# Negating each expert's weights on GpSimd in four parts, with one adding transfer behind each part

**Trace summary.** The page is one execution under the profiler, slowest core; times in us unless marked ns, Lnnn a source line. Parts: engine busy times, 40 slices in busy tenths (PEclk is TensorE's granted clock), DMA queues, the critical chain, the costliest instruction groups (busy, mean ns, idle before and its releaser), DMA issues.

```text
span 340.0 us, 9646 instructions
## 1 busy us (share of the span) xinstructions
PE 296.3 (87%) x2004; PEld 269.1 (79%) x2005; DVE 284.1 (84%) x1020; ACT 229.2 (67%) x730; POOL 76.4 (22%) x100
## 2 busy tenths in 40 slices
PE   1347999989997999699979989999799999999990
PEld 1236799988986998599868978899689999999980
DVE  2846888998989799968997899888979888888875
ACT  2342877777777777758865867688658887777760
POOL 2013333151524135123512360203600000000000
PEclk9999999999999999999999999999999999999996
DMA  5949994999699799969996899755992222200101
GB/s 142 277 117 327 325 226 116 374 300 224 207 351 264 166 329 316 223 181 341 277 220 204 266 280 213 247 168 165 291 200 70 73 58 67 55 15 16 32 15 31
DMA packets 44573, 66.04 MB, mean 194 GB/s; under 512 B 5712, under 2 KB 36240, under 8 KB 42768
## 3 DMA queue, kind: packets, MB, share of 16 engines
q0 software_dynamic: 16320, 48.24, 53.4%
q1 hardware_dynamic: 27872, 17.34, 20.3%
q10 hardware_dynamic: 368, 0.33, 0.3%
HBM read 46.48 MB, written 4.72 MB: 151 GB/s over the span
## 4 chain that ended last, share of the span: by engine, by line
PE 62%; DVE 14%; issue 10%; ACT 7%; DMA 4%; DVEq 1%; ACTq 1%; POOL 1%; SPq 0%
PE ps_wo L909 8%; PE ps_wo L910 7%; PE ps_wo L914 7%; PE ps_wi L884 7%; PE ps_wi L885 7%; PE ps_wi L889 7%; PE ps_ht L926 6%; PE ps_l L968 4%; ACT ht_sb L546 4%; DMA wo_raw<-in_wo 3%; PE ps_yt L959 3%; PE ps_l L988 2%; DVE by_half L824 2%; ACT g_sb L537 1%; DVE y_sb L831 1%
## 5 line engine op out<-in xcount | busy, mean ns | idle before, releaser
L546 ACT ACTIVATE ht_sb<-ps_ht,small_sb 128x128 f32<-128x128 f32 x288 | 82.9, 382 | 1.9 <-PE ps_ht L926 1.1
L909 PE MATMUL ps_wo<-wo_sb,ht_hi 128*128 x288 | 73.2, 285 | 0.3
L910 PE MATMUL ps_wo<-wo_sb,ht_hi 128*128 x288 | 72.7, 285 | 0.0
L531 ACT ACTIVATE yt_hi<-ps_yt 128x256 fp32r<-128x256 f32 x36 | 13.9, 385 | 75.0 <-PE ps_yt L959 75.0
L884 PE MATMUL ps_wi<-wi_sb,yt_hi 128*128 x144 | 63.3, 440 | 0.0
L885 PE MATMUL ps_wi<-wi_sb,yt_hi 128*128 x144 | 57.3, 398 | 0.0
L909 PEld LDWEIGHTS ps_wo<-wo_sb,ht_hi 128*128 128x128 f32 x288 | 54.5, 189 | 2.6 <-issue 1.3
L910 PEld LDWEIGHTS ps_wo<-wo_sb,ht_hi 128*128 128x128 f32 x288 | 54.5, 189 | 0.0
L731 DVE TENSOR_TENSOR ht_lo<-ht_sb,ht_hi 128x512 fp32r<-128x512 f32 x72 | 49.8, 692 | 1.2 <-ACT ht_hi L554 0.2
L914 PE MATMUL ps_wo<-wo_sb,ht_lo 128*128 x288 | 46.3, 283 | 1.2 <-DVE ht_lo L731 1.2
L554 ACT ACTIVATE ht_hi<-ht_sb 128x512 fp32r<-128x512 f32 x72 | 46.8, 649 | 0.2
(11 more groups left out here) (137 smaller groups left out, 525.5 us busy)
## 6 DMA issues: line engine op xcount, KB each, us to landing
wi_raw<-in_wi POOLq DMA_DIRECT2D x8, 1024.0 KB, 5.7
wo_raw<-in_wo POOLq DMA_DIRECT2D x8, 1024.0 KB, 8.7
wi_sb<-in_wi POOLq DMA_DIRECT2D x7, 1024.0 KB, 10.6
wo_sb<-in_wo POOLq DMA_DIRECT2D x7, 1024.0 KB, 14.3
wi_sb<-wi_raw POOLq DMA_DIRECT2D x7, 1024.0 KB, 9.0
wo_sb<-wo_raw POOLq DMA_DIRECT2D x7, 1024.0 KB, 9.5
xt_sb<-in_x_t SPq DMA_DIRECT2D x72, 64.0 KB, 4.1
x_sb<-in_x SPq DMA_DIRECT2D x72, 64.0 KB, 5.5
```

Source lines behind the costliest of these rows:

```text
L546: last = nc.scalar.activation(ht_sb[:, at:at + P], ps_ht[:, n, c * P:c * P + P], ACT.Gelu, bias=bi_sb[:, ds(expert * NIC + (n * CPB + c), 1)])
L909: mm(o, ht_hi[:, c * P:c * P + P], wo_sb[:, ds(wo_at + c * D, D)], start=False, stop=False)
L910: mm(o, ht_hi[:, c * P:c * P + P], wo_sb[:, ds(wo_at + (WSZ + c * D), D)], start=False, stop=False)
```

**Starting point.**

| quantity | value |
|---|---|
| median of three runs | 340.37 us (340.09 to 340.65) |
| the profiled execution | 341.82 us, span 340.0 us, granted TensorE clock 0.992 |
| TensorE matmul busy | 296.3 us (87%) |
| VectorE busy | 284.1 us (84%) |
| ScalarE busy | 229.2 us (67%) |
| GpSimd busy | 76.4 us (22%) |
| chain that ended last | TensorE 62%, VectorE 14%, issue 10%, ScalarE 7%, DMA 4%, GpSimd 1% |
| negations on GpSimd | 14, median 1.93 us (inner weights) and 1.91 us (outer weights) |

**Task.**

```python
def _L1_cond_ref(input_tensor, expert_idx, Wi, bi, Wo, bo, gamma, beta):
    Wi_b = Wi[expert_idx]                       # 8 experts of 256 x 1024
    Wo_b = Wo[expert_idx]                       # 8 experts of 1024 x 256
    h = gelu(einsum('bsh,bhi->bsi', input_tensor, Wi_b) + bi_b[:, None, :])
    o = einsum('bsi,bih->bsh', h, Wo_b) + bo_b[:, None, :]
    r = o + input_tensor
    y = (r - mean(r)) * rsqrt(var(r) + LN_EPS)
    return y * g_b[:, None, :] + be_b[:, None, :]
x = _L0_cond_ref(x, itok_B_0_15, ...)           # down, gelu, domain matrix, up, residual, layer norm
x = _L1_cond_ref(x, itok_B_0_7, ...)
```

**Patch.** The negation of 2048 columns becomes four of 512 columns. Behind each, GpSimd waits for that part alone and issues a transfer with addition for the same columns. Each matrix thus has four negations and four adding transfers in place of one of each, and the final waits count four times as many increments. The wait for the raw values moves ahead of the negation. The elements computed and the bytes moved stay the same.

```diff
+QUARTERS = 4
...
-            def negate(tile, r, n):
-
-                nc.gpsimd.tensor_scalar(place(tile, r, 1), place(tile, r, 0).bitcast(F32), -1.0, 1.0,
-                                        ALU.mult, ALU.mult).then_inc(s_negated, 1)
-                pool.wait_ge(s_negated, n)
+            def subtract_high(tile, raw, summed, r, n):
+
+                for q in range(QUARTERS):
+                    part = slice(q * WSZ // QUARTERS, (q + 1) * WSZ // QUARTERS)
+                    nc.gpsimd.tensor_scalar(place(tile, r, 1)[:, part], place(tile, r, 0)[:, part].bitcast(F32),
+                                            -1.0, 1.0, ALU.mult, ALU.mult).then_inc(s_negated, 1)
+                    pool.wait_ge(s_negated, (n - 1) * QUARTERS + q + 1)
+                    pool.dma_start(place(tile, r, 1)[:, part], raw[:, part], accum_op=ALU.add).then_inc(summed, 16)
...
                 pool.wait_ge(s_wi_hi, 16 * r)
-                negate(wi_sb, r, 2 * r - 1)
                 pool.wait_ge(s_raw_wi, 16 * (r + 1))
-                pool.dma_start(place(wi_sb, r, 1), wi_raw[:], accum_op=ALU.add).then_inc(s_wi_sum, 16)
+                subtract_high(wi_sb, wi_raw, s_wi_sum, r, 2 * r - 1)
                 pool.wait_ge(s_wo_hi, 16 * r)
-                negate(wo_sb, r, 2 * r)
                 pool.wait_ge(s_raw_wo, 16 * (r + 1))
-                pool.dma_start(place(wo_sb, r, 1), wo_raw[:], accum_op=ALU.add).then_inc(s_wo_sum, 16)
-                pool.wait_ge(s_wi_sum, 16 * r)
+                subtract_high(wo_sb, wo_raw, s_wo_sum, r, 2 * r)
+                pool.wait_ge(s_wi_sum, 16 * QUARTERS * r)
                 tell(2 * r, s_wi_split)
-                pool.wait_ge(s_wo_sum, 16 * r)
+                pool.wait_ge(s_wo_sum, 16 * QUARTERS * r)
                 pool.wait_ge(s_gb, 32 * (r + 1))
                 tell(2 * r + 1, s_wo_split)
```

**Outcome.** Run time went up by 3.9%.

The changed kernel took 354.01 us (351.92 to 355.61, four runs) against 340.51 us for the kernel before on the same chip: a ratio of 1.0394 with a 95% interval of 1.0337 to 1.0451. It is 13.5 us slower. All ratios here leave out executions that took over 1.5% longer than the shortest of the same kernel.

What follows compares the result with a forecast made beforehand. TensorE was taken to set the pace, held up by VectorE, which has 0.9 us to spare per step. 6.3 us gained from spreading less 1.9 us for further instructions gave 4.4 us: 336.0 us, between 332.0 and 340.8.

Steps and rivals of the forecast that it cites:

- TensorE follows VectorE, and the notice of ready weights is not on the path: TensorE, 87% busy, waits on VectorE results or "issue", never for ready weights; earlier or later weights are worth nothing by themselves.
- A negation shuts VectorE out: During a GpSimd negation of 1.95 us, a VectorE operation on 128x2 elements took 1.89 us.
- An issue leaves VectorE free, so the gaps between the parts are free: Between four stalls of about 0.5 us, VectorE gets a wait and an issue of up to 0.9 us.
- Short, spread stalls are absorbed better than long ones: An expert's two negations spread over about 14 us, not 6: one step more, whose 0.9 us to spare is recovered.
- 6.3 us gained from spreading: VectorE recovers 0.9 us in one further step, 7 times: 6.3 us gained.
- 1.9 us lost for further instructions: 42 further instructions at 0.09 us or more each add 3.8 us of VectorE stall, half absorbed: 1.9 us lost.
- The price of one stall: The 14 negations cost about 9 us of TensorE's waits, 0.65 us for each VectorE stall of 1.9 us.
- The strongest case for the other side: VectorE, nearly full, cannot recover the same total stall plus 3.8 us; with extra waits, 343 us; chance of slower 0.14.

**Why the prediction was wrong.**

The prediction was 336.0 us, between 332.0 and 340.8, with 0.74 for faster. Measured were 354.0 us, against 340.5 us before. The direction was wrong.

**The main cause.** Each negation but the first of an inner matrix stands right behind GpSimd's issue of a transfer, 7 of 8 parts of every expert. Such a negation, which reads SBUF, kept VectorE shut out longer than its work takes: a part of 512 columns takes 0.61 us when it stands alone, and around one behind an issue a VectorE operation of 0.16 us took 1.31 us. The total stall of VectorE (the time of each record over the median of its like) rose from 20.8 us to 41.0 us, and the kernel lost 13.5 us. With the same operations reordered, so that four negations ran first and the four issues behind them, the kernel took 331.3 us. With the changed order kept and only a waited one-element memset between an issue and the next negation, it took 334.3 us, the longest stall fell from 1.17 to 0.45 us and the total to 14.0 us.

**TensorE follows VectorE, and the notice of ready weights is not on the path: right.** VectorE's busy time rose by 19.8 us with the same instructions, and TensorE's waits for two VectorE results, y_sb and z_parts, rose from 6.3 to 14.1 us after the first 45 us. No wait of TensorE named ready weights.

**A negation shuts VectorE out: right, and shown to be mostly its reading.** With the negations replaced by memsets that write the same parts and read nothing, with all issues, waits and transfers in place, the kernel took 325.1 us and the total stall fell from 41.0 to 9.0 us. The Trainium skill, "SBUF — State Buffer", section "Who interferes with whom", says that a VectorE instruction with two SBUF inputs contends with a GpSimd instruction that reads SBUF, and not with one that only writes it. The trace agrees: with the memsets, the 20 stalls left were all at single-input TENSOR_SCALAR operations. By the same section of the Trainium skill, such operations can be in a mode that contends with GpSimd whether it reads or writes.

**An issue leaves VectorE free, so the gaps between the parts are free: this is the step that failed.** The prediction put four stalls of about 0.5 us in place of each long one, with a wait and an issue of up to 0.9 us between them as time for VectorE. It read that off one row, an issue of 0.87 us with a 128x512 operation at its usual 0.69 us during it. In the kernel before almost every issue had idle time or another issue behind it. An issue by itself does leave VectorE nearly free: with one negation and four issues per matrix, operations kept 0.16 and 0.69 us during four issues with no negation behind them. But where the next negation stood behind the running issue, a VectorE operation of 0.16 us took 3.29 us, and that kernel took 350.1 us. A waited memset behind its issues brought it back to 341.5 us (the median of ten executions that scatter from 335.7 to 345.2 us), beside 340.05 us for the kernel before, with the issues all kept. The gaps that the prediction gave to VectorE, about 1.2 us between parts, shrank: part follows part about every 1.8 us, VectorE is shut out for up to 1.3 us of that, and then some 0.5 us remain.

**Short, spread stalls are absorbed better than long ones: in line with the runs, but not shown by itself.** One negation with four transfers had 7.7 us more stall than the kernel before, in pieces of up to 3.33 us, and lost 9.6 us; the changed kernel had 20.2 us more, in pieces of up to 1.17 us, and lost 13.5 us. The prediction had 6.3 us gained from spreading and 1.9 us lost for further instructions. The spreading came about and did not pay: in the changed kernel the first expert's negations run from 38.4 to 52.0 us, 13.6 us where the kernel before took 6 to 8 us. No loss from the number of instructions showed: with 56 memsets more, the changed kernel was faster. Four negations back to back with one transfer took 337.0 us, and four negations followed by four transfers 331.3 us, 9 us under the kernel before, with no issues between the negations. The total stall itself fell in both, from 20.8 to about 15 us, which the prediction had not counted on: it had taken the total as fixed and 3.8 us more. A long negation blocks the first VectorE operation that meets it to its end; between short waited ones VectorE has turns, and each held operation mostly lost about 0.4 us.

**The price of one stall was low too.** The prediction took the 14 negations to cost about 9 us, 0.65 us each. Without the reading the kernel took 325.1 us even with the 42 further issues, 15.4 us under the kernel before, or 1.1 us for each of the 14.

**The strongest case for the other side** named the same total of stall falling on steps that cannot recover, at 343 us. Its direction was right. Its reason was not: the total did not stay, it doubled.

**The sum of the loss.** All waits of TensorE over the whole span add up to 34.4 us before and 40.3 us after, 5.9 us more. Its busy time is 5.9 us more as well (302.2 less 296.3), together 11.8 of the 12.5 us by which the span grew. The busy part is not work: the matmuls number the same, and the idle time ahead of two groups of weight loads grew by 3.1 and 2.8 us, from 1.6 and 6.5. In the kernel after (busy us, mean ns, idle us before):

```profile
L891 PEld LDWEIGHTS ps_wi<-wi_sb,yt_lo 128*128 128x128 f32 x144 | 26.8, 190 | 9.3 <-DVE yt_lo L767 3.3
L916 PEld LDWEIGHTS ps_wo<-wo_sb,ht_lo 128*128 128x128 f32 x288 | 39.4, 190 | 4.7 <-DVE ht_lo L733 4.5
```

Both belong to products that wait for a low part from VectorE. That this idle time is the same 5.9 us is suggested by the sizes and not shown.

**What stays open.** At which moment a negation behind an issue begins to shut VectorE out, and when it stops, is not settled. Stalls began up to 0.4 us before the negation's record did, and lasted to its end after single issues. But with four parts first, the part that stood behind the other matrix's issues held no VectorE operation up by more than 0.66 us, and in two cases released VectorE 0.6 to 0.7 us before these issues had ended. GpSimd's records also overlap one another there. Open too is why four parts with four transfers (331.3 us) beat four parts with one transfer (337.0 us), with nearly equal total stalls, 15.4 and 14.9 us. TensorE's waits after 45 us differ by 5.5 us (2.4 and 7.9 us), and 5.1 us of that is "issue", time for which the profile names no wait, ahead of the first product of a step; it is there in the kernel of 337.0 us and not in that of 331.3 us. What it waits for is not shown.

**What to carry to other kernels.**

Cutting a GpSimd operation that reads SBUF into short, waited pieces can free a VectorE whose chain of small operations sets the pace. Here it did so when the pieces ran first and the issues of transfers came afterwards, and it lost time when nearly every piece stood directly behind an issue. Before giving an engine the gaps between two kinds of operations, look for a row where exactly these two follow each other; rows in which each stands alone do not show how they overlap.

**What was not expected of the hardware.**

- A reading GpSimd operation behind a running issue: a VectorE operation of 0.16 us took 3.29 us beside a negation of 2048 columns, where one beside a negation standing alone took 1.89 us.
- GpSimd's record of an operation right behind an issue is longer by a similar amount for a small and a large one: the one-element memset takes 0.33 us there and 0.09 us alone, a part of 512 columns 0.92 us and 0.61 us.
- A GpSimd operation that only writes 128x512 elements, 0.83 us behind an issue, made a TENSOR_SCALAR on 128x2 elements take 0.80 us, where it takes 0.16 us when free. Another such write left a VectorE operation with two inputs in SBUF, which ran wholly within it, at its usual 0.69 us.
